# Engine loops written out at build time in a four-layer graph network

### What does this kernel compute?

```python
h = relu(layernorm(x));  x = x + relu(adj @ (h @ W) + b)                    # layer 0
h = relu(layernorm(x))                                                      # layer 1
hi = h @ W1[:H];  hj = h @ W1[H:]
z = relu(hi[:, :, None, :] + hj[:, None, :, :] + b1)       # 64 x 128 x 128 x 128
y = layernorm(z @ W2 + b2) * gamma + beta
x = x + einsum('bij,bijh->bih', adj, y)
h = relu(layernorm(x));  x = x + normalised_adj @ (h @ theta) + bias        # layer 2
h = relu(layernorm(x));  x = x + where(mask, mlp((1 + eps) * h + adj^T h), 0)   # layer 3
```

### Which lines change?

Every `Fori` on an engine becomes a Python `for`, so that the loop's variable is an integer at build time, each engine's program is straight code without branches, and all counts and addresses are constants. `wait_apart` goes: 16 calls become a plain `wait_ge`, and the unused semaphore `passed` is dropped. The order of work on each engine, the tiles, the rings and what each wait waits for are as before.

```diff
         def all_steps(eng, step):
             for q in range(SLOTS):
                 step(0, q)
-            with eng.Fori(1, ROUNDS) as r:
+            for r in range(1, ROUNDS):
                 for q in range(SLOTS):
                     step(r, q)
...
-        def wait_apart(eng, semaphore, count):
-
-
-            eng.wait_ge(semaphore, count)
-            eng.sem_inc(passed, 1)
...
-            with sp.Fori(1, GRAPHS // GRING) as t:
+            for t in range(1, GRAPHS // GRING):
                 for h in range(GRING):
                     next_graph(t * GRING + h, h)
...
             def pool_pair(it, k):
-                wait_apart(pool, z_ready, 2 * group_at(it, k) + 4)
+                pool.wait_ge(z_ready, 2 * group_at(it, k) + 4)
                 pool_hidden(group_at(it, k + RING), k + RING)
                 pool_hidden(group_at(it, k + RING + 1), k + RING + 1)
...
-            with pool.Fori(0, ITERS - 1) as it:
+            for it in range(0, ITERS - 1):
                 for k in range(0, BODY, 2):
                     pool_pair(it, k)
...
-            with act.Fori(0, ITERS - 1) as it:
+            for it in range(0, ITERS - 1):
                 for k in range(0, BODY, 2):
                     act_pair(it, k)
...
             def hidden(g, k):
-                wait_apart(dve, staged[gslot(k)], turn(g, k) * 48 + 48)
+                dve.wait_ge(staged[gslot(k)], turn(g, k) * 48 + 48)
...
-            with dve.Fori(0, ITERS - 1) as it:
+            for it in range(0, ITERS - 1):
                 for k in range(0, BODY, 2):
                     pair(it, k)
...
-            with pe.Fori(0, ITERS) as it:
+            for it in range(0, ITERS):
                 for k in range(BODY):
                     product(it, k)
```

More of the change, by code:

```diff
@@ L198, in cols4 @@
             return t[:, bass.ds(n * NB, NB)].rearrange("p (b o) -> p b o", o=1).broadcast_to([P, NB, P])
-        weights_in = sem("weights_in"); passed = sem("passed")
+        weights_in = sem("weights_in")
         const_step = sem("const_step"); pool_const = sem("pool_const"); ident_ready = sem("ident_ready")
@@ L278, in _ @@
                 sp.sem_inc(a_stored[c], 16)
-            with sp.Fori(1, ROUNDS) as r:
+            for r in range(1, ROUNDS):
                 for c in range(SLOTS):
@@ L310, in next_graph @@
             def next_graph(b, h):
-                wait_apart(sp, summed, b * P - (GRING - 1) * P)
+                sp.wait_ge(summed, b * P - (GRING - 1) * P)
                 load_graph(b, h)
                 load_rows(b, h)
-            with sp.Fori(1, GRAPHS // GRING) as t:
+            for t in range(1, GRAPHS // GRING):
                 for h in range(GRING):
@@ L371, in beta_term @@
             def beta_term(n, c, k):
-                wait_apart(pool, ln[1].h, n + 1)
+                pool.wait_ge(ln[1].h, n + 1)
                 nc.gpsimd.tensor_tensor(T1[c][:], rows4(BETAR), cols4(S, n), ALU.mult).then_inc(beta_prod, 1)
             def beta_add(n, c, k):
-                wait_apart(pool, beta_prod, n + 1)
+                pool.wait_ge(beta_prod, n + 1)
                 nc.gpsimd.tensor_tensor(chunk(X, n), chunk(X, n), T1[c][:], ALU.add).then_inc(beta_added, 1)
@@ L393, in pool_hidden @@
                 if first_unit(k) == 0:
-                    wait_apart(pool, staged[gslot(k)], turn(g, k) * 48 + 48)
+                    pool.wait_ge(staged[gslot(k)], turn(g, k) * 48 + 48)
                 for u in range(len(on_act(k)) + len(on_dve(k)), UG):
@@ L423, in scale_u @@
                 else:
-                    wait_apart(pool, l3_agg, n + (1 - SLOTS))
-                    wait_apart(pool, u_kept, n * NB + NB)
+                    pool.wait_ge(l3_agg, n + (1 - SLOTS))
+                    pool.wait_ge(u_kept, n * NB + NB)
                 nc.gpsimd.tensor_tensor(H[c][:], chunk(PB, n), rows4(GAMR), ALU.mult).then_inc(u_scaled, 1)
             def add_bias2(n, c, k):
-                wait_apart(pool, ln[2].h, n + 1)
+                pool.wait_ge(ln[2].h, n + 1)
                 nc.gpsimd.tensor_tensor(chunk(X, n), chunk(X, n), rows4(BIAS2R), ALU.add).then_inc(bias_added, 1)
@@ L447, in norm_relu @@
             def norm_relu(L, n, c, rs, nm, ready):
-                wait_apart(act, ready, n + 1)
+                act.wait_ge(ready, n + 1)
                 for b in range(NB):
@@ L586, in norm_var @@
             def norm_var(L, n, c):
-                wait_apart(dve, L.stats, n + 1)
+                dve.wait_ge(L.stats, n + 1)
                 for b in range(NB):
@@ L623, in stats1 @@
             def stats1(n, c, k):
-                wait_apart(dve, x1_ready, n + 1)
+                dve.wait_ge(x1_ready, n + 1)
                 norm_stats(ln[1], n, c)
@@ L683, in inverse @@
             def inverse(m, k):
-                wait_apart(dve, std_ready, m + 1)
+                dve.wait_ge(std_ready, m + 1)
                 nc.vector.reciprocal(RSTD[:, pslot(k)], STD[:, pslot(k)]).then_inc(rstd_ready, 1)
@@ L709, in fold @@
             def fold(g, k):
-                wait_apart(dve, summed, g * UG + UG)
+                dve.wait_ge(summed, g * UG + UG)
                 nc.vector.tensor_tensor(FOLD[:], UP[:, gslot(k), 0:2, :], UP[:, gslot(k), 2:4, :],
@@ L714, in keep_u @@
             def keep_u(g, k):
-                wait_apart(dve, folded, turn(g, k) * GRING + (1 + (HEAD + k) % BODY // GPG))
+                dve.wait_ge(folded, turn(g, k) * GRING + (1 + (HEAD + k) % BODY // GPG))
                 nc.vector.tensor_tensor(PB[:, bass.ds(g * UG - (GPG - 1) * UG, P)], FOLD[:, 0, :], FOLD[:, 1, :],
@@ L776, in stats2 @@
             def stats2(n, c, k):
-                wait_apart(dve, x2_ready, n + 1)
+                dve.wait_ge(x2_ready, n + 1)
                 norm_stats(ln[2], n, c)
@@ L796, in stats3 @@
             def stats3(n, c, k):
-                wait_apart(dve, x3_ready, n + 1)
+                dve.wait_ge(x3_ready, n + 1)
                 norm_stats(ln[3], n, c)
```

### Where does the old version spend its time?

One profiled execution on the slowest core, in us unless ns is written; L12 is line 12 of the kernel. 1 busy time (PEld: TensorE's weight loads), 2 busy tenths in 40 slices (PEclk: granted clock), 3 DMA queues, 4 the chain that ended last, 5 costly groups with the idle time before them and its releaser, 6 DMA issues.

```text
span 2895.4 us, 90432 instructions
## 1 busy us (share of the span) xinstructions
PE 2654.5 (92%) x19809; PEld 2370.3 (82%) x19809; DVE 2640.5 (91%) x10717; ACT 2656.7 (92%) x18147; POOL 2569.3 (89%) x7022
## 2 busy tenths in 40 slices
PE   5789999999999999999999999999999999999978
PEld 4578888888888888888888888888888888888867
DVE  6869899999989989999998998999899899899988
ACT  6889999999999999999999999999999999999956
POOL 3599999999999999999999999999999999999732
PEclk9999999999999999999999999999999999999979
DMA  3310000000000000000000000000000000000012
GB/s 98 102 29 10 11 10 11 7 10 11 10 11 7 10 11 10 11 7 10 11 10 10 8 11 11 10 9 9 10 11 10 7 11 11 11 10 21 2 34 69
DMA packets 96483, 49.98 MB, mean 17 GB/s; under 512 B 30673, under 2 KB 95825, under 8 KB 95825
## 3 DMA queue, kind: packets, MB, share of 16 engines
q1 hardware_dynamic: 95824, 42.83, 5.4%
HBM read 23.93 MB, written 10.49 MB: 12 GB/s over the span
## 4 chain that ended last, share of the span: by engine, by line
POOL 62%; PE 12%; issue 9%; ACT 9%; DVE 6%; DMA 1%; SPq 0%; ACTq 0%; POOLq 0%; DVEq 0%
POOL ARENA L397 62%; ACT JUNK L523 6%; PE PS L914 6%; DVE ARENA L704 4%; PE PS L839 3%; PE PS L905 1%; ACT ARENA L450 1%; DMA ARENA<-in_adj 1%; ACT ARENA L509 1%; PE PS L950 1%; PE PS L875 0%; POOL ARENA L364 0%; PE PS L874 0%; DVE RSTD L685 0%; SPq L274 0%
## 5 line engine op out<-in xcount | busy, mean ns | idle before, releaser
L397 POOL TENSOR_SCALAR ARENA<-NAS,PBS 128x128 f32<-128x128 f32 x6912 | 2451.4, 377 | 116.6 <-PE PS L914 116.6
L523 ACT ACTIVATE JUNK<-PS 128x128 bf16<-128x128 f32 x8192 | 2187.3, 453 | 134.1 <-PE PS L914 134.1
L704 DVE SCALAR_TENSOR_TENSOR ARENA<-PS,W,ARENA 128x128 f32<-128x128 f32 x7936 | 2148.1, 332 | 43.1 <-issue 43.0
L523 ACT ACTIVATION_READ_ACCUMULATOR JUNK<-PS 128x1 f32 x8192 | 2133.3, 386 | 0.0
L914 PE MATMUL PS<-NW2C,ARENA 128*128 128x128 f32 x14848 | 2023.3, 278 | 0.0
L914 PEld LDWEIGHTS PS<-NW2C,ARENA 128*128 128x128 f32 x14848 | 1951.7, 195 | 50.2
L905 PE MATMUL PS<-AROWS,SEL 128*128 128x512 bf16 x2048 | 796.3, 389 | 95.6 <-DVE ARENA L704 84.3
L509 ACT ACTIVATE ARENA<-NAS,PBS 128x128 f32<-128x128 f32 x768 | 450.2, 600 | 0.4 <-POOL ARENA L368 0.4
L914 PE MATMUL PS<-W2C,ARENA 128*128 128x128 f32 x1536 | 321.5, 292 | 56.8 <-issue 48.2
L914 PEld LDWEIGHTS PS<-W2C,ARENA 128*128 128x128 f32 x1536 | 255.2, 192 | 139.9 <-issue 99.5
L905 PEld LDWEIGHTS PS<-AROWS,SEL 128*128 128x128 bf16 x2048 | 199.3, 97 | 200.1 <-DVE ARENA L704 158.4
(11 more groups left out here) (86 smaller groups left out, 863.4 us busy)
## 6 DMA issues: line engine op xcount, KB each, us to landing
ARENA<-in_adj SPq DMA_DIRECT2D x32, 256.0 KB, 3.6
a_scratch<-ARENA SPq DMA_DIRECT2D x16, 384.0 KB, 3.5
AROWS<-a_scratch SPq DMA_DIRECT2D x64, 96.0 KB, 2.0
X<-in_x SPq DMA_DIRECT2D x16, 256.0 KB, 3.7
PBS<-PB SPq DMA_DIRECT2D x64, 64.0 KB, 1.8
NAS<-NA SPq DMA_DIRECT2D x64, 64.0 KB, 2.1
ADJS<-in_adj SPq DMA_DIRECT2D x64, 64.0 KB, 1.9
out_x<-X SPq DMA_DIRECT2D x16, 256.0 KB, 2.4
```

The source lines that it names most:

```text
L397: ins = nc.gpsimd.tensor_scalar(HID[:, slot(k), u, :], NAS[:, gslot(k), :], PBS[:, gslot(k), j:j + 1], -BIG, ALU.min, ALU.max)
L523: ins = nc.scalar.activation(JUNK[:, b % (BANKS // 2), u, :], PS[:, b, u * P:u * P + P], ACT.Square, accum_out=VAR[:, slot(k), i:i + 1])
L704: ins = nc.vector.scalar_tensor_tensor(out=UP[:, h, u, :], in0=z, scalar=W[:, pslot(k), w:w + 1], in1=UP[:, h, u, :], op0=ALU.mult, op1=AL ...
```

### How fast was the old version?

| what | value |
|---|---|
| time, median of 3 runs | 2901.24 us (2899.64 to 2902.26) |
| the profiled execution, its own time | 2897.08 us |
| its span | 2895.4 us |
| mean granted TensorE clock | 0.965 |
| busy: PE, PEld, DVE, ACT, POOL | 92%, 82%, 91%, 92%, 89% |
| instructions in the profile | 90432 |
| instruction transfers (q8 and q14) | 3.52 MB and 3.63 MB |
| chain that ended last, by engine | POOL 62%, PE 12%, issue 9%, ACT 9%, DVE 6% |
| POOL idle before L397, released by PE | 116.6 us |
| ACT idle before L523, released by PE | 134.1 us |

### What was predicted before the run?

Layer 1 was taken as full inside its passes, losing time at their ends, with ACT (ScalarE) then setting the pace. From 2901 us, 130 for 21 ends and 10 for outer stages gave 2761 us, range 2735 to 2815.

### Faster or slower?

The kernel now needs 3.9% less time.

The changed kernel takes 2788.57 us, the median of four runs (2786.48 to 2789.64). Beside it the kernel before took 2901.75 us. The ratio is 0.9608, with a 95% interval from 0.9592 to 0.9625: 113 us less. The profiled execution took 2789.64 us, with a span of 2787.9 us. (The text on the change above counts 16 calls of `wait_apart`; the diff replaces 17.)

A forecast was written before the change was run, and what follows sets the result against it.

The forecast's parts named there:

- The end of a pass as what the change saves: Layer-1 loop: passes are full inside, their ends are the loss; about 6.2 us saved for each of 21, 130 us.
- ACT then sets the pace: Layer 1 written out: ACT (ScalarE), busy 99.94 of 100 us, sets two pairs in 9.52 us, 24 pairs in 114.2 us.
- The cost of the waits in GpSimd's issue: Constant waits shorten POOL's (GpSimd's) issue, but nothing was given for that, since ACT (ScalarE) would set the pace.
- The outer stages: Branches and register counts of the two outer stages: 10 us saved, an allowance rather than a reading.
- Longer programs cost nothing: Instruction fetching: longer programs cost nothing new, since the loop's body was already fetched anew in every pass (7.15 MB of transfers).
- The clock as the way to end slower: PE (TensorE) without pauses: an eighth of 512 pairs at half clock adds about 300 us, near 3060; slower overall 0.04.

### Why was the prediction right, and where a step of it missed?

**The main cause.** The kernel became faster because TensorE no longer stops at the end of each pass of its layer-1 loop (a pass is 24 pairs of groups). With TensorE's program alone as before the change and all others written out the kernel took 2885.6 us, a ratio of 0.9972 to the kernel before; with everything written out the ratio was 0.9608. Each of the 20 branches back held two stops of TensorE, of 2.7 and 3.0 us at one of them, and then matmuls at the lower clock. The ends of the passes cost 5.3 us each (24 pairs in 121.1 us before, in 115.8 after), which over 20 of them is 106 us of the 113. ScalarE's own branch counts too once TensorE's are gone: with ScalarE's layer-1 loop alone put back the ratio was 0.9679. What TensorE's loops written out alone would give was not measured.

**The larger half of it is a second stop that depends on where the body lies.** It came after seven instructions. With 16 empty instructions ahead of the loop and nothing else changed in the kernel before, it was gone: 2827.5 us, a ratio of 0.9775, a pass of 117.4 us. Part of its price is the clock: the lower level followed all 20 double stops, but only 11 of these 20 single ones, and a pass with it took 118.0 us against 116.8. The change removes the second stop by the way, with the loop. The rest, from 117.4 to 115.8 us a pass, is the first stop behind the branches, 2.5 to 3.2 us on TensorE and 2.1 to 2.4 on ScalarE. That these stops are waits for instructions is shown as far as times can show it: what TensorE needed was there, each of the 40 stops before the change held one 16 KB transfer of instructions to TensorE that began with it, and moving the body moved one stop away. The Trainium skill (Runtime: NRT & Kernel Launch, section "Instruction fetch mechanics") says that instructions come in blocks fetched one after the other, and that a taken branch to a target outside the window has to wait for a transfer. By that rule the first stop is the transfer of the branch's target; the trace agrees, with one transfer in each first stop and 2.73 us for one of them. The second stop would then be the wait for the block behind it, which is argued from the rule and from the transfer in that stop. The same section gives 16 KiB for a block; the trace agrees, with 3.52 MB in 215 transfers on TensorE's queue. It counts 256 instructions in one, which no run here measured.

**The end of a pass as what the change saves: right in kind, too large by a fifth.** The prediction took the in-pass stretches as full and the ends as the loss. It took 6.2 us for each, 130 us in all, from GpSimd's 120.46 us against 24 pairs at ScalarE's pace of 4.76 us in the written-out last 48 groups. The measured saving was 5.3 us a pass. It also counted 21 ends, one for each of TensorE's passes; the last pass has no branch back, and the trace has 20. What made an engine stop at an end it did not say.

**The step that failed: "ACT then sets the pace".** The term for 24 pairs, 114.2 us, was 1.6 us too small; they take 115.8. GpSimd sets the pace, at 4.825 us for a pair. With one of its 27 units in two pairs left out, a pair took 4.75 us and the kernel 0.9506 of the time before. That would be 2758 us beside the 2901.75, close to the 2761 us that the prediction gave for the change itself; that the two agree is partly luck, since the 2761 us count on 10 us from the outer stages that did not come. GpSimd needs 13.5 times 0.3435 us, that is 4.64, and about 0.18 us more for its units that come late beside VectorE's minimum, fold and kept sum (1.46 us in eight pairs, summed from its start times). What makes them late was not taken away by any run: with VectorE's unit made by another instruction form the ratio was 0.9611, no gain. The last 48 groups, from which the prediction read the pace, could not show this. The stops of TensorE had let GpSimd run far ahead: in the kernel before TensorE started a group about 11 us after GpSimd had started the group's last unit, and up to 19 us after it behind a stop. GpSimd lost some of that lead between the stops, got it back at the next one, and lived on it in the last 48 groups. Without the stops the lead is gone from about 330 us on, and TensorE starts each group 0.51 us after the start of GpSimd's last unit of it. By the spans the gain was 107.5 us against the forecast's 140: 20 times 1.6, or 32 us, were lost to GpSimd, 11 us to the outer stages, 6 us to the end that is not there, and 13 came back since a pass of the kernel before took 121.1 us in the mean and not 120.46 (20 times 0.64). That leaves 104 us; about 2 of the missing 3 to 4 come from the first two passes of the changed kernel, which took 114.3 and 115.3 us while GpSimd still had a lead.

**The cost of the waits in GpSimd's issue: right, for another reason.** The prediction gave nothing for it, since ScalarE would set the pace; GpSimd sets it, and shows no idle time with the separate waits either. With the separate waits kept and the loops written out the ratio was 0.9606 against 0.9608.

**The outer stages: 10 us expected, none found.** They went from 309.3 to 310.1 us. This was an allowance that no row carried.

**Longer programs cost nothing: right, and an understatement.** The instruction transfers fell from 7.15 to 4.98 MB. The prediction saw that the loop's body was fetched anew in every pass, but not that the engine waits for the first of these transfers; that wait is what the change saves.

**The clock as the way to end slower: it did not come.** Without pauses the granted clock stayed at its full level from 179 to 2647 us, nearly all of the 2477.8 us of layer 1, with TensorE busy for 2378.19 of them. The lower level, 0.50, had stood behind the double stop of the kernel before, where TensorE had been busy for 0.39 of 4 us.

### What carries over to other kernels?

Where the engines are balanced to a few per cent, look at the ends of the passes first: find the longest idle times of each engine, see whether they come once a pass, and ask which engine stopped first with its inputs ready. A stop a few instructions into a loop's body can hang on where the body lies, and a few empty instructions ahead of the loop are a cheap test for it before everything is written out; a transfer of instructions that begins with the stop points the same way. And read the new pace from all engines' own work per unit, not from a stretch in which one of them still has a lead that the stalls have given it.

### What did the runs show of the hardware that was not expected?

- Sixteen semaphore increments, executed once, made the kernel before 2.25% faster (ratio 0.9775), and in the kernel with TensorE's old program alone they took 2885.6 to 2806.9 us.
- A branch back stopped TensorE for 2.5 to 3.2 us and ScalarE for 2.1 to 2.4 us although TensorE's data were there; with one of them at a time a pass grew by 0.7 to 0.9 us only, since GpSimd alone needs 115.8 us for it and the others less.
- In the five kernels with TensorE's loop every one of its stops (20 to 40 in each) held one transfer of instructions on its queue, and the next matmul came 1.2 to 1.9 us after the landing.
- VectorE's minimum (128x128) and kept sum, which use SBUF alone, come with a GpSimd instruction beside them late by 0.11 to 0.15 us, the minimum with one tensor operand as with two, and the fold with the minimum behind it by 0.37 us; its reciprocal of 128x16 comes with none. The Trainium skill (SBUF — State Buffer, section "SBUF: two separate sides") says that the two engines share a pair of ports, which a VectorE instruction takes when it has two SBUF inputs or runs in a two-port mode. The trace agrees for the tensor-tensor form, with a delay of 0.12 us beside a minimum of 0.28 us; whether the tensor-scalar form ran in such a mode no run here shows.
